# Marking equal keys of an edge list over 1024 keys instead of 512 for half of its table adds

## The edit

Super-tiles are handled in pairs, 128 in all. Pairs 16 to 31 and 54 to 105 are joined: both halves' keys are spread into two PSUM banks, and each of the eight columns is compared with all 1024 keys in one instruction that reads 1024 elements a lane instead of 512. A joined pair is one unit of eight adds to one table; the other pairs stay two units of four. Units take turns between the two tables. 68 pairs (544 adds) are joined, 50 of them coded in the edge loop and 18 in the first experts. Spare addresses double to 1024 behind each table. In the edge loop the first list's rows get a PSUM bank of their own, and the destination rows use one bank instead of two.

```diff
+        PAIR_OF = 2 * SUPER
-        BEFORE2 = flat(ROWS[:, 4, :], 300, 2 * SUPER - 1, 128)
+        BEFORE2 = flat(ROWS[:, 4, :], 300, 2 * PAIR_OF - 1, 128)
...
+        FIRST_PAIRS, MORE = (S2 - LATE) // 2, 20
...
+        def joined(p):
+            return 16 <= p < 32 or 54 <= p < 106
...
+        def key2_rows(pe, p, h, bank):
+            s = 2 * p + h
+            if p:
+                pe.wait_ge(sem("keys_coded"), PAIR_OF * (p - 1) + (PAIR_OF if h or joined(p - 1) else SUPER))
+            for part in range(3):
+                ins = pe.matmul(PS[:, bank, :], PICK[:, s % 128:s % 128 + 1].to_broadcast([128, 128]),
+                                upper(KEY2_ROWS[s // 128][:, part, :]), start=part == 0, stop=part == 2)
+            ins.then_inc(sem("key2_rows"), 1)
...
+        def key2_codes(dve, p, h, junk, bank):
+            both = joined(p)
+            dve.wait_ge(sem("key2_rows"), 2 * p + (2 if both else h + 1))
+            for i in range(SUPER):
+                q = h * SUPER + i
+                n = PAIR_OF * p + q
+                before = 1 if both or (p and joined(p - 1)) else 3
+                if n > before:
+                    dve.wait_ge(sem("keys_coded"), n - before)
+                width = PAIR_OF if both else SUPER
+                place = q if both else i
+                weights = BEFORE2[:, PAIR_OF - 1 - place:PAIR_OF - 1 - place + width, :].rearrange("p s n -> p (s n)")
+                slot = q % 2 * 2 if both else q % SUPER
+                dve.scalar_tensor_tensor(junk[:, slot:slot + width // SUPER, :].rearrange("p a n -> p (a n)"),
+                                         PS[:, bank + (0 if both else h):bank + (2 if both else h + 1), :]
+                                         .rearrange("p a n -> p (a n)"), K2F[:, n:n + 1], weights,
+                                         ALU.is_equal, ALU.mult, accum_out=PAIR_CNT[:, n:n + 1]
+                                         ).then_inc(sem("keys_coded"), 1)
...
+        adds = []
+        for p in range(S2 // 2):
+            for parts in ([list(range(PAIR_OF * p, PAIR_OF * (p + 1)))] if joined(p) else
+                          [list(range(PAIR_OF * p + SUPER * h, PAIR_OF * p + SUPER * (h + 1))) for h in range(2)]):
+                adds.append(parts)
+        table_of = {n: u % 2 for u, parts in enumerate(adds) for n in parts}
+        before_of = {parts[0]: sum(len(other) for other in adds[u % 2:u:2]) for u, parts in enumerate(adds)}
...
         def add_pair2(pool, n):
-            s, c = n // SUPER, n // SUPER % 2
-            if n % SUPER == 0:
-                pool.wait_ge(sem("pairs2_coded"), batch_of(s))
-                if s >= 2:
-                    pool.wait_ge(sem(f"pairs2_added{c}"), 16 * SUPER * (s // 2))
+            c = table_of[n]
+            if n % PAIR_OF == 0:
+                pool.wait_ge(sem("pairs2_coded"), batch_of(n // PAIR_OF))
+            if before_of.get(n, 0):
+                pool.wait_ge(sem(f"pairs2_added{c}"), 16 * before_of[n])
             add_pair(pool, pairs2[c], f"pairs2_added{c}", PAIR_IDX, PAIR_CNT, n)
```

More of the change, by code:

```diff
@@ L49 @@
 LOCAL = 40
-ACROSS = ("stage_", "cleared", "key_rows", "keys_coded", "pairs2_coded", "zeroed", "t0_stored", "rows_added", "rows_in", "rows_coded", "pairs_added",
+ACROSS = ("stage_", "cleared", "key2_rows", "keys_coded", "pairs2_coded", "zeroed", "t0_stored", "rows_added", "rows_in", "rows_coded", "pairs_added",
           "pairs_coded", "pairs2_added",
@@ L117, in build @@
         sums = [dram(f"sums{c}", [N + 128, AGG]) for c in range(2)]
-        pairs1 = dram("pairs1", [PAIRS + 128 * SUPER, 1])
-        pairs2 = [dram(f"pairs2_{c}", [PAIRS + 128 * SUPER, 1]) for c in range(2)]
-        SPARES = sb("SPARES", [128, SUPER])
+        PAIR_OF = 2 * SUPER
+        pairs1 = dram("pairs1", [PAIRS + 128 * PAIR_OF, 1])
+        pairs2 = [dram(f"pairs2_{c}", [PAIRS + 128 * PAIR_OF, 1]) for c in range(2)]
+        SPARES = sb("SPARES", [128, PAIR_OF])
         def rows_of(table):
@@ L317, in build @@
         SRCF = flat(WORK, 2 * K1, K1)
-        KMS = ROWS[0:P, 4, 1200:1200 + K1]
+        KMS = WORK[0:P, K1:2 * K1]
         BF16 = mybir.dt.bfloat16
@@ L337, in spares_of, with by_pair, spares_by_pair @@
         def spares_of(rows, n):
-            return SPARES[0:rows].unsqueeze(1).to_broadcast([rows, n // SUPER, SUPER])
+            return SPARES[0:rows, 0:SUPER].unsqueeze(1).to_broadcast([rows, n // SUPER, SUPER])
+        def by_pair(v):
+            return v.rearrange("p (s q) -> p s q", q=PAIR_OF)
+        def spares_by_pair(n):
+            return SPARES[:].unsqueeze(1).to_broadcast([128, n // PAIR_OF, PAIR_OF])
         NORM_GROUPS = ((0, 3), (3, NC))
@@ L441, in setup_dve @@
             st.go(dve.tensor_copy(SROW[96:128], SPARE[96:128, 0:1].to_broadcast([32, K1])))
-            for q in range(SUPER):
+            for q in range(PAIR_OF):
                 st.go(dve.tensor_scalar(SPARES[:, q:q + 1], SPARE[:, 1:2], 128.0 * q, None, ALU.add))
@@ L446, in setup_dve @@
             st.wait()
-            st.go(dve.tensor_copy(by_super(PAIR1_IDX[96:128]), SPARES[96:128].unsqueeze(1)
+            st.go(dve.tensor_copy(by_super(PAIR1_IDX[96:128]), SPARES[96:128, 0:SUPER].unsqueeze(1)
                                   .to_broadcast([32, K1 // SUPER, SUPER])))
@@ L469, in build @@
         SM = flat(ROWS[:, 3, :], 1940, K1)
-        LOW = flat(ROWS[:, 4, :], 1600, P)[0:P]
+        LOW = flat(WORK, 2 * K1, P)[0:P]
         BEFORE1 = flat(XTF, 0, 2 * SUPER - 1, P)[0:P]
-        JUNK_EARLY = flat(XTF, 1000, SUPER, SUPER * 128)
-        JUNK_LATE = flat(ROWS[:, 3, :], 0, SUPER, SUPER * 128)
+        JUNK_EARLY = flat(XTF, 1000, PAIR_OF // 2, SUPER * 128)
+        JUNK_LATE = flat(ROWS[:, 3, :], 0, PAIR_OF // 2, SUPER * 128)
+        JUNK1 = flat(ROWS[:, 2, :], 200, 2, SUPER * P)[0:P]
@@ L475, in build, with pairs_of @@
         ZP, ZL = 25, 80
         S2, LATE = K2 // SUPER, 80
-        EXTRA = S2 - LATE - 2 * (NG - 1)
-        MORE = (NG - 1) // EXTRA
-        def keys_of(g):
+        FIRST_PAIRS, MORE = (S2 - LATE) // 2, 20
+        assert FIRST_PAIRS == NG - 1 + (NG - 1) // MORE
+        def pairs_of(g):
             if g == 0:
                 return []
-            first = 2 * (g - 1) + min((g - 1 + MORE - 1) // MORE, EXTRA)
-            return list(range(first, first + (3 if (g - 1) % MORE == 0 and (g - 1) // MORE < EXTRA else 2)))
@@ L489, in steps_of @@
[L489 to L499, removed]
-            for part in range(3):
-                ins = pe.matmul(PS[0:lanes, bank, 0:SUPER * lanes], pick.to_broadcast([pick.shape[0], lanes]),
-                                upper(rows[:, part, :]), start=part == 0, stop=part == 2)
-            ins.then_inc(sem("key_rows"), 1)
@@ L505, in key_codes @@
[L505 to L509, removed]
-            for q in range(SUPER):
[L511 to L517, removed]
+            first = g - 1 + (g - 1) // MORE
@@ new lines, in pairs_of, with key1_rows @@
+            return list(range(first, first + (2 if g % MORE == 0 else 1)))
+        assert [p for g in range(NG) for p in pairs_of(g)] == list(range(FIRST_PAIRS))
+        def joined(p):
+            return 16 <= p < 32 or 54 <= p < 106
+        def key1_rows(pe, g):
+            for part in range(3):
+                ins = pe.matmul(PS[0:P, 1, 0:SUPER * P], PICK[0:S1, g:g + 1].to_broadcast([S1, P]),
+                                upper(KEY1_ROWS[:, part, :]), start=part == 0, stop=part == 2)
+            ins.then_inc(sem("key1_rows"), 1)
@@ new lines, in key2_rows, with key1_codes @@
+        def key2_rows(pe, p, h, bank):
[6 more added lines that the diff above has]
+            ins.then_inc(sem("key2_rows"), 1)
+        def key1_codes(dve, g):
+            dve.wait_ge(sem("key1_rows"), g + 1)
+            for q in range(SUPER):
+                k = GR * g + q
+                if k >= 2:
+                    dve.wait_ge(sem("keys1_coded"), k - 1)
+                weights = BEFORE1[:, SUPER - 1 - q:2 * SUPER - 1 - q, :].rearrange("p s n -> p (s n)")
+                dve.scalar_tensor_tensor(JUNK1[:, k % 2, :], PS[0:P, 1, 0:SUPER * P], KEYF[0:P, k:k + 1], weights,
+                                         ALU.is_equal, ALU.mult, accum_out=PAIR1_CNT[0:P, k:k + 1]
+                                         ).then_inc(sem("keys1_coded"), 1)
@@ L544, in edges_sp @@
             for table in (pairs1, *pairs2):
-                sp.dma_start(table[PAIRS:PAIRS + 128 * SUPER, :].rearrange("(p a) o -> p (a o)", p=64),
-                             ZERO[0:64, 0:2 * SUPER]).then_inc(sem("zeroed1" if table is pairs1 else "zeroed2"), 16)
+                sp.dma_start(table[PAIRS:PAIRS + 128 * PAIR_OF, :].rearrange("(p a) o -> p (a o)", p=64),
+                             ZERO[0:64, 0:2 * PAIR_OF]).then_inc(sem("zeroed1" if table is pairs1 else "zeroed2"), 16)
             for g in range(1, NG):
@@ L560, in edges_pe @@
             pe.wait_ge(sem("cleared_ones"), 1)
-            step = 0
```

(85 more changed lines are left out.)

## What the kernel has to compute

```python
N, D = x.shape                                   # 2500, 256
src = concat([edge_index[0], arange(N)])         # 131072 edges and the loops
dst = concat([edge_index[1], arange(N)])
e = leaky_relu(a_src[src] + a_dst[dst], 0.2)
ee = exp(e - segment_max(e, dst)[dst])
alpha = ee / (segment_sum(ee, dst)[dst] + 1e-16)
agg = segment_sum(h[src] * alpha[:, :, None], dst)
```

## Where the time went without the edit

| | before |
|---|---|
| median of three runs | 6163.33 us |
| profiled execution, own time | 6217.01 us |
| its span | 6215.2 us |
| TensorE busy | 4982.6 us (80%) |
| VectorE busy | 3507.5 us (56%) |
| GpSimd busy | 3156.6 us (51%) |
| chain that ended last: GpSimd issuing adds (L724) | 22% |
| chain: landing of those adds | 13% |

### Profiler output for the unedited kernel

The page is one execution under the profiler, slowest core; times in us unless marked ns, Lnnn a source line. Parts: engine busy times, 40 slices in busy tenths (PEclk is TensorE's granted clock), DMA queues, the critical chain, the costliest instruction groups (busy, mean ns, idle before and its releaser), DMA issues.

```text
span 6215.2 us, 70248 instructions
## 1 busy us (share of the span) xinstructions
PE 4982.6 (80%) x23435; PEld 2962.0 (48%) x23497; DVE 3507.5 (56%) x7225; ACT 1630.9 (26%) x2765; POOL 3156.6 (51%) x2151
## 2 busy tenths in 40 slices
PE   5777767766999889988578794376765998999999
PEld 3444444444555665576566563373222333222266
DVE  6766555653566211111344310399996999777754
ACT  2111111112222002200231210126773001666521
POOL 5768888888888777877677768302220000000000
PEclk8887777676999889998787797699998999999999
DMA  7767666666544875587998776894443010323200
GB/s 185 153 138 136 122 127 122 127 96 57 11 16 8 97 67 19 12 93 70 171 128 79 52 83 24 113 206 110 110 112 80 29 29 23 82 80 82 78 15 27
DMA packets 558579, 523.31 MB, mean 84 GB/s; under 512 B 263641, under 2 KB 489874, under 8 KB 557159
## 3 DMA queue, kind: packets, MB, share of 16 engines
q1 hardware_dynamic: 295560, 427.90, 31.9%
q0 software_dynamic: 261696, 90.13, 25.1%
q10 hardware_dynamic: 1028, 1.52, 0.1%
HBM read 365.58 MB, written 153.75 MB: 84 GB/s over the span
## 4 chain that ended last, share of the span: by engine, by line
POOL 27%; PE 23%; DMA 20%; issue 15%; DVE 10%; SPq 5%; ACT 1%; DVEq 0%; POOLq 0%; ACTq 0%
POOL pairs L724 22%; DMA pairs<-PAIR_CNT,PAIR_IDX 13%; PE PS L2346 6%; PE PS L2183 5%; SPq L187 4%; DVE WORK L1987 4%; DVE MXS L2224 4%; DMA WORK<-x_table,WORK 4%; POOL sums L776 3%; DMA sums<-WORK,XT 3%; POOL WORK L763 2%; PE PS L1011 2%; PE PS L983 2%; PE PS L2204 2%; PE PS L601 2%
## 5 line engine op out<-in xcount | busy, mean ns | idle before, releaser
L724 POOL DMA_INDIRECT pairs<-PAIR_CNT,PAIR_IDX x1364 | 2151.3, 1577 | 608.8 <-issue 433.5
L776 POOL DMA_INDIRECT sums<-WORK,XT x340 | 531.0, 1562 | 180.3 <-issue 101.8
L601 PE MATMUL PS<-WORK,IDENT 125*125 125x256 f32 x680 | 305.9, 542 | 359.4 <-DMA WORK<-x_table,WORK 358.8
L515 DVE SCALAR_TENSOR_TENSOR XT<-PS,ROWS 128x512 f32<-128x512 f32 x704 | 483.0, 746 | 144.0 <-PE PS L501 143.5
L2417 DVE SCALAR_TENSOR_TENSOR WORK<-WORK 125x1000 f32<-125x1000 f32 x400 | 462.2, 1197 | 152.8 <-ACT WORK L2385 152.1
L1627 PE MATMUL PS<-IDENT,WORK 125*125 125x125 f32 x1920 | 259.4, 304 | 279.4 <-DMA WORK<-pairs 194.9
L1661 DVE CUSTOM_DVE_ANT_0 ROWS<-ROWS 125x1250 f32<-125x1250 f32 x200 | 280.8, 1457 | 346.2 <-ACT ROWS L1647 346.2
L2183 PE MATMUL PS<-ROWS 32*125 32x500 f32 x3200 | 451.3, 633 | 28.8 <-DVE MXS L2224 19.2
L2224 DVE TENSOR_REDUCE MXS<-PS 125x4 f32<-125x2000 f32 x200 | 438.8, 2235 | 22.5 <-PE PS L2204 18.5
L2385 ACT ACTIVATE WORK<-PS 125x1000 f32<-125x1000 f32 x400 | 380.0, 1002 | 239.5 <-PE PS L2334 239.5
L644 ACT ACTIVATE WORK<-PS 125x256 f32<-125x256 f32 x340 | 131.0, 385 | 1158.8 <-PE PS L601 1158.8
(11 more groups left out here) (338 smaller groups left out, 8100.3 us busy)
## 6 DMA issues: line engine op xcount, KB each, us to landing
WORK<-pairs SPq DMA_DIRECT2D x400, 218.8 KB
pairs<-ROWS SPq DMA_DIRECT2D x75, 976.6 KB, 7.2
WORK<-pairs SPq DMA_DIRECT2D x48, 1093.8 KB
WORK<-pairs SPq DMA_DIRECT2D x80, 546.9 KB
pairs<-PAIR_CNT,PAIR_IDX POOLq DMA_INDIRECT x1364, 4.1
WORK<-pairs SPq DMA_DIRECT2D x40, 382.8 KB
XT<-pairs SPq DMA_DIRECT2D x12, 1093.8 KB
mask_t<-ROWS SPq DMA_DIRECT2D x40, 273.4 KB
```

Source lines behind the costliest of these rows:

```text
L515: dve.scalar_tensor_tensor(junk[0:lanes, q, 0:SUPER * lanes], PS[0:lanes, bank, 0:SUPER * lanes], cols[0:lanes, at], weights, ALU.is_equal ...
L601: pe.matmul(PS[0:P, 2 + k % 2, 0:D], IDENT[0:P, 0:P], GATH[0:P, k % 8, :], start=False, stop=True).then_inc(sem("edge_added"), 1)
L724: pool.indirect_dma_start(table, bass.IndirectOffsetOnAxis(idx[:, n:n + 1], 0), cnt[:, n:n + 1], None, compute_op=ALU.add).then_inc(sem(do ...
L776: pool.indirect_dma_start(sums[c], bass.IndirectOffsetOnAxis(SROW[:, k:k + 1], 0), SUMMED[:, k % 8, :], None, compute_op=ALU.add).then_inc ...
```

## A guess before measuring

The prediction took GpSimd's adds, waiting beside heavy loads until about 3950 us, to bound the kernel: 6163 - 105 (shorter waits) + 15 (VectorE's marking), about 6073 us; it predicted 6075 us, range 6030 to 6140 us.

## Measured

Faster: a run takes 0.71% less time than it did.

| | before | after |
|---|---|---|
| median, first comparison | 6165.2 us | 6117.78 us (6111.36 to 6123.56) |
| ratio | | 0.9929, 95% interval 0.9908 to 0.9949 |
| ratio, measured again later | | 0.9915, 0.9889 to 0.9940 |
| profiled execution, its span | 6217.01 us, 6215.2 us | 6111.36 us, 6109.5 us |

The change made the kernel faster by 47 us going by the medians (44 us going by the ratio), about half of the 88 us that were forecast. The time lies inside the forecast range of 6030 to 6140 us, 43 us above its point. The two traces are 106 us apart, the medians only 47: the traced execution of before is 54 us over the median of its timed ones, and that of after is not.

What follows compares the result with a forecast made beforehand.

Steps and rivals of the forecast that it cites:

- Waits beside loads cost about 140 us, of which units of eight take 105: GpSimd's adds, from the edge loop's end: about 140 us of extra wait removable, a quarter kept by later landings, 105 us off.
- The DMA engines may set the pace and take the gain back (6180 us): DMA engines (0.90 to 0.97 busy beside loads), not add latency, set the pace: no gain, 6180 us; slower given 0.10.
- VectorE's wider marking costs 15 us: 544 markings read twice the elements, at most 375 us more, mostly in the edge loop's idle time; 15 us charged.
- The other engines have waited since 3802 us, so there is room for 145 us: Other engines wait from about 3802 us for adds ending near 3950 us, leaving room for some 145 us.

## Looking back

### Why the prediction was half right

The main cause of the measured outcome: issuing the adds in units of eight takes most of the waits out of GpSimd's adds, but this is worth less in the timed runs than in the traces, and the last part of it is lost because the other engines then end last. With the same sequence of units, and with all 68 joined pairs coded in the edge loop, the adds still ended last, and the kernel took 6093.87 us against 6161.46 us before on the same chip: 68 us less. The change took 6111.09 us there, 50 us less. In its trace the other engines end 45 us later than before (3847 instead of 3802 us), since marking 18 joined pairs stretches the first experts from 459 to 531 us; 17 us of time is what that place of the marking costs. The gain needs the units: without any joined pair the kernel took 0.9988 of the time before, with the wider marking but units of four 0.9989, and the change, in other comparisons, 0.9915 to 0.9929.

- **Waits beside loads cost about 140 us, of which units of eight take 105.** This is the step that failed, by its size. The mechanism was right: in the traces the idle time before the adds fell by 118 us, and beside loads 99 to 107 adds went in 200 us instead of 84 to 97. But the waits were read from one traced execution of 6217.01 us, 54 us over the timed median, and were then taken off that median. In the timed runs units of eight gave 68 us where the adds ended last, not 105; had the adds there gone out as early as in the trace of the change, 11 us earlier, an estimate is 79 us. That a shorter execution holds fewer waits shows in the adds' lines of three kernels with units of four: before (traced execution 6217.01 us), no pair joined (6199.02 us), and the wider marking alone (6172.88 us) had 608.8, 598.2 and 581.8 us of idle time before the adds.

```profile
L760 POOL DMA_INDIRECT pairs<-PAIR_CNT,PAIR_IDX x1364 | 2148.3, 1575 | 598.2 <-issue 418.2
L760 POOL DMA_INDIRECT pairs<-PAIR_CNT,PAIR_IDX x1364 | 2152.9, 1578 | 581.8 <-issue 418.9
```

- **The DMA engines may set the pace and take the gain back (6180 us).** Did not happen: with up to sixteen adds in flight the pace rose at DMA shares of 0.84 to 1.02. The Trainium skill's page "DMA: Bandwidth & Descriptors" (section "Anatomy of one DMA — SWDGE (gpsimd) path") says that completion latency and not setup dominates the fixed cost of such a DMA; that more adds in flight went faster agrees with it. Its figure of about 2.0 us does not fit here: before the change landings had a median of 4.6 us between 1700 and 1900 us, and the long ones on the chain between 2000 and 3500 us took 5.3 to 15.6 us, most of them over 9 us.
- **VectorE's wider marking costs 15 us.** The number came out nearly right, by luck: the marking in the first experts costs 17 us. The busy time was well bounded (at most 375 us more; 144 plus 400 columns at 0.534 us are 291 us), and in the edge loop it fell into idle time, the pairs 16 to 31 included: the loop's last product started at 1409 to 1417 us with the change and at 1413 us before. But the mechanism was missed. The 18 pairs in the first experts were priced as VectorE's time only, and there TensorE has to wait for the marking, since a joined pair holds both banks: 57.7 us of such waits in the trace, 72 us on the stage. They reach the end because those engines became the last.
- **The other engines have waited since 3802 us, so there is room for 145 us.** This step failed too, twice. The room was taken as fixed, while the change itself moved its floor back by 45 us. And it was read from the same long traced execution. If its 54 us all lie in the adds' waits, 145 - 54 - 45 = 46 us is left, and 47 us was measured; the three traces above show this for a part only (27 us of idle time on 44 us of time).

What stays open: why the traced execution of before was that long. Tracing as such is not shown to be the reason: of two other kernels that the adds bound, one was 15 us over its median when traced and one 10 us under it. The median of the kernel before also differed by 28 us between two chips. Also open is why, with units of eight and no wider marking, but with half of those adds in two extra tables, TensorE still ended at 3845 us, though the first experts took 459 us: the stages after the second experts took 923 us, where all other traces have 864 to 893 us. VectorE's waits for loads from the tables grew there, to 36.6 us from 14.5 us with the change. So the first experts are not the only stage that can hold that end back.

### What to carry to other kernels

When a change shortens the chain that ended last, find the engine that comes next, and ask whether the change delays that one; the gain is the distance between the two ends after the change, not before it. Price extra work on an idle engine by what waits for it in program order, above all where a double buffer becomes a single one. Check a trace's own time against the timed runs before reading waits or a room from it: what one long execution waits is not there to be taken off the median.

### What was unexpected of the hardware

Adds of one element each, 128 to a DMA, kept going nearly at GpSimd's own pace (99 to 107 in 200 us, 109 in a quiet stretch) while the DMA engines were 0.84 to 1.02 busy with loads and with the adds themselves, once more of them were in flight; 84 to 97 went before. And the time of the kernel before depended on the comparison: it ran between 6170.80 and 6204.23 us on one chip (median 6189.49 us) and between 6146.31 and 6176.77 us on another (6161.46 us). Why is not shown, nor whether the change would be slower on the first of the two: it was not timed there.
